# Node tiles moved in parts of 112 and 13 partitions, skip rows stored by SyncE

## The chip, the core and the metric

The kernel runs on one core of a Trainium2 chip, in one launch. The metric is the device time of a plain execution in microseconds (us), the median of the runs. A profile is one further execution, taken with the hardware profiler; its times are those of that execution. Engines: TensorE (PE), VectorE (DVE), ScalarE (ACT), GpSimd (POOL) and SyncE (SP), which only issues transfers here.

## What is computed

The input is x, 6250 nodes of 256 features, with 200,000 edges, sorted by target. A graph attention layer is followed by a mixture of experts, each on a layernormed x and added back to it:

```python
# graph layer, on layernorm(x)
proj = (x @ Wp.T).reshape(-1, H, FO)              # H = 8 heads of FO = 32
scores_src = jnp.sum(proj * a_src, axis=-1)
scores_trg = jnp.sum(proj * a_trg, axis=-1)
s = leaky_relu(scores_src[src] + scores_trg[trg], 0.2)
exp_s = jnp.exp(s - jnp.max(s))
denom = segment_sum(exp_s, trg, N)
attn = exp_s / (denom[trg] + 1e-16)
out = segment_sum(proj[src] * attn[:, :, None], trg, N)
out = out + (x @ Wskip.T).reshape(-1, H, FO)      # the skip rows
out = elu(out.reshape(-1, H * FO) + bias)
# then: softmax router, top 2 of 8 experts, gelu FFN 256 -> 1024 -> 256, weighted sum
```

## The kernel before

The work is done in stages, one `nc.Block` each, and at the end of a block all engines meet: `edge_tables` (indices and keys of the edges), `node_phase`, `edge_phase` (the long one: gathers of projected rows and sums by target), `route_phase`, `expert_phase` and `combine_phase`. The change lies in `node_phase` alone.

`node_phase` (line 316) goes through the 6250 nodes in NT = 50 tiles of NP = 125 nodes, one node per partition, as 25 pairs; u = 0 or 1 is the tile within a pair and picks one of two buffers of everything. For a tile it loads x, layernorms it, turns it, and multiplies it by two weight matrices of 264 columns: the first gives the table row (256 projected values and 8 source scores), stored to `proj_table`, the second the skip row (256 values) and 8 target scores. The skip row with the bias goes to `skip_rows` in HBM. Each of the three transfers of a tile (x in, table row out, skip row out) covers all 125 partitions with about 1 KB each.

Five engines run their own programs, in order, tied by semaphores:

- SP (line 365 to 368) loads x: for pair i and u it waits until `xn` of pair i - 1 is written (`xn_ready`), since `xin` has one buffer per u, and issues one transfer.
- DVE runs `normalize(i + 1)`, then `results(i)`. `normalize` (389) takes for each u the statistics of `xin` (392), the aggregate (396), waits for ACT's square root, then the reciprocal (398) and `xn` (401). `results` (404) writes for each u the skip row `srow` (411), keeps the target scores (413), and takes the running maxima of the table row's scores (417) and of the target scores (419), for which it waits for `trow`. Before it writes `srow` it waits for the stores of the pair before, both `srow_stored` and `trow_stored`.
- PE runs `project(i)`, then `turn(i + 1)`: 16 matmuls of 264 columns (482), then four transposes (470). `project` of a pair waits for the maxima (`dve_out`) of the pair before, since these read its PSUM banks.
- ACT runs `deviations(i + 1)` (506), then for each u `copy_turned(i + 1, u)` (512) and `results(i, u)` (520, the table row), then `store(i, u)` for both u (522): it waits for the table row and the skip row, and issues both stores (526, 527).
- The stage ends when all stores have landed (542 to 544) and DVE has worked out a bound for the edge stage's exponent from the maxima (429 to 447).

`NODE_PARTS` (line 33) is the pair of slices 0 to 112 and 112 to 125. In the kernel before, only `combine_phase` uses it: there every load of `c_y` (1481) and store of `c_total` (1508) goes as two transfers of 112 and 13 partitions. The loads of `xrow` in the expert stage (1254) cover 128 partitions.

Of the kernel before, what the change touches and what calls it, by code (L numbers as in the profile page):

```python
# [30 lines left out]
NP = 125  # L31
NT = N // NP
NODE_PARTS = (slice(0, 112), slice(112, NP))
# [36 lines left out]
def tile(t, n=NP):  # L70

    return bass.ds(t * n, n)


def value_of(engine, count):
# [240 lines left out]
def node_phase(nc, m, bank, x, Wp, a_src, a_trg, Wskip, bias, Wr, br, table, skip_rows):  # L316

    with ExitStack() as ctx:
# [6 lines left out]
        def sems(name, n=2):  # L325
            return [sem(f"{name}{k}") for k in range(n)]
# [7 lines left out]
        xin, xn, xt = sb("xin", [NP, 2, D]), sb("xn", [NP, 2, D]), sb("xt", [P, 2, KD, NP])  # L334
        stats, mv = sb("stats", [NP, 2, 6]), sb("mv", [NP, 2, 2])
        std, rstd = sb("std", [NP, 2]), sb("rstd", [NP, 2])
        trow, srow = sb("trow", [NP, 2, ROW]), sb("srow", [NP, 2, D])
# [5 lines left out]
        x_loaded, norm_step, std_done, xn_ready = (sems(s) for s in ("x_loaded", "norm_step", "std_done", "xn_ready"))  # L343
        xt_psum, xt_ready, projected, trow_ready, srow_ready, dve_out = (sems(s) for s in (
            "xt_psum", "xt_ready", "projected", "trow_ready", "srow_ready", "dve_out"))
        trow_stored, srow_stored = sems("trow_stored"), sems("srow_stored")
# [6 lines left out]
        @block.sync  # L353
        def _(sp):
            for done in m["spent"]:
                sp.sem_clear(done)
            sp.dma_start(wp[:], Wp.rearrange("(c p) d -> p c d", p=P)).then_inc(w_loaded, 16)
            sp.dma_start(wskip[:], Wskip.rearrange("(c p) d -> p c d", p=P)).then_inc(w_loaded, 16)
            with nc.allow_non_contiguous_dma(reason="256 words, once"):
                for k, a in enumerate((a_src, a_trg)):  # L360
                    sp.dma_start(a_cols[:, k, :], a.rearrange("o (c q) f -> (q f) (o c)", c=KD)).then_inc(w_loaded, 16)
            sp.dma_start(bias_b[:], bias.rearrange("(o d) -> o d", o=1).to_broadcast([NP, D])).then_inc(w_loaded, 16)
            sp.dma_start(m["wr"][:], Wr.rearrange("(k p) e -> p k e", p=P)).then_inc(w_loaded, 16)
            sp.dma_start(m["br"][:], br.rearrange("(o e) -> o e", o=1).to_broadcast([NP, NX])).then_inc(w_loaded, 16)
            with sp.Fori(0, NT // 2) as i:
                for u in range(2):
                    sp.wait_ge(xn_ready[u], i)
                    sp.dma_start(xin[:, u, :], x[tile(2 * i + u), :]).then_inc(x_loaded[u], 16)

        @block.vector  # L370
        def _(dve):
            nc.vector.memset(m["st_parts"][:], 0.0)
            nc.vector.memset(a_heads[:], 0.0).then_inc(heads_zero, 1)
            nc.vector.memset(maxima[:], -3e38).then_inc(heads_zero, 1)
            dve.wait_ge(w_loaded, 16 * LOADS)
            dve.wait_ge(heads_zero, 2)

            for k in range(2):
                for c in range(KD):
                    for q in range(P // FO):  # L380
                        at = slice(q * FO, (q + 1) * FO)
                        h = k * H + c * (P // FO) + q
                        nc.vector.tensor_copy(a_heads[at, c, h:h + 1], a_cols[at, k, c:c + 1]).then_inc(heads, 1)
            for k in range(KD):
                dve.wait_ge(w_turned, k + 1)
                for w, b, s in ((w_table, 3 * k, 0), (w_skip, 3 * k + 1, H)):
                    nc.vector.tensor_copy(w[:, k, 0:D], bank[b][:, 0:D]).then_inc(w_ready, 1)
                    nc.vector.tensor_copy(w[:, k, D:ROW], bank[3 * k + 2][:, s:s + H]).then_inc(w_ready, 1)
            def normalize(i):
                for u in range(2):  # L390
                    dve.wait_ge(x_loaded[u], 16 * (i + 1))
                    nc.vector.bn_stats(stats[:, u, :], xin[:, u, :]).then_inc(norm_step[u], 1)
                    after = value_of(dve, 3 * i + 1)
                    dve.wait_ge(begun, 1)
                    dve.wait_ge(norm_step[u], after)
                    nc.vector.bn_aggr(mv[:, u, :], stats[:, u, :]).then_inc(norm_step[u], 1)
                    dve.wait_ge(std_done[u], i + 1)
                    nc.vector.reciprocal(rstd[:, u:u + 1], std[:, u:u + 1]).then_inc(norm_step[u], 1)
                    dve.wait_ge(norm_step[u], 3 * i + 3)
                    dve.wait_ge(xt_psum[u], i)  # L400
                    nc.vector.tensor_scalar(xn[:, u, :], xin[:, u, :], mv[:, u, 0:1], rstd[:, u:u + 1],
                                            ALU.subtract, ALU.mult).then_inc(xn_ready[u], 1)

            def results(i):
                for u in range(2):
                    t = 2 * i + u
                    ps = bank[4 + u]
                    dve.wait_ge(projected[u], i + 1)
                    dve.wait_ge(srow_stored[u], 16 * i)
                    dve.wait_ge(trow_stored[u], 16 * i)  # L410
                    nc.vector.tensor_tensor(srow[:, u, :], ps[0:NP, 0:D], bias_b[:], ALU.add
                                            ).then_inc(srow_ready[u], 1)
                    nc.vector.tensor_copy(st_all[:, bass.ds(t, 1), :].rearrange("p a h -> p (a h)"), ps[0:NP, D:ROW])

                    dve.wait_ge(dve_out[1 - u], 2 * i + 2 * u)
                    dve.wait_ge(trow_ready[u], i + 1)
                    nc.vector.tensor_tensor(maxima[:, 0, :], maxima[:, 0, :], trow[:, u, D:ROW], ALU.max
                                            ).then_inc(dve_out[u], 1)
                    nc.vector.tensor_tensor(maxima[:, 1, :], maxima[:, 1, :], ps[0:NP, D:ROW], ALU.max
                                            ).then_inc(dve_out[u], 1)  # L420

            normalize(0)
            with dve.Fori(0, NT // 2 - 1) as i:
                normalize(i + 1)
                results(i)
            results(NT // 2 - 1)
            dve.wait_ge(dve_out[1], NT)

            nc.vector.tensor_reduce(top[0:NP, :], maxima[:], X, ALU.max).then_inc(max_step, 1)
            parts = [m["st_parts"][0:NP, 0:NT, q * H:(q + 1) * H] for q in range(PARTS)]  # L430
            nc.vector.tensor_copy(parts[0], st_all[:]).then_inc(st_step, 1)
            dve.wait_ge(st_step, 1)
            nc.vector.tensor_tensor(st_rest[:], st_all[:], parts[0], ALU.subtract).then_inc(st_step, 1)
            dve.wait_ge(st_step, 2)
            nc.vector.tensor_copy(parts[1], st_rest[:]).then_inc(st_step, 1)
            dve.wait_ge(st_step, 3)
            nc.vector.tensor_tensor(parts[2], st_rest[:], parts[1], ALU.subtract)
            dve.wait_ge(max_pe, 1)
            nc.vector.tensor_reduce(bound[0:2, 0:1], bank[6][0:2, 0:NP], X, ALU.max).then_inc(max_step, 1)
            dve.wait_ge(max_pe, 2)  # L440
            nc.vector.tensor_copy(bound[:, 1:2], bank[7][:, 0:1]).then_inc(max_step, 1)
            dve.wait_ge(max_step, 3)
            nc.vector.tensor_scalar(top[:, 0:1], bound[:, 1:2], SLOPE, None, ALU.mult).then_inc(max_step, 1)
            dve.wait_ge(max_step, 4)
            nc.vector.tensor_tensor(top[:, 1:2], top[:, 0:1], bound[:, 1:2], ALU.max).then_inc(max_step, 1)
            dve.wait_ge(max_step, 5)
            nc.vector.tensor_scalar(m["neg_bound"][:], top[:, 1:2], -1.0, None, ALU.mult)
# [51 lines left out]
        def _(act):  # L499
# [15 lines left out]
            def results(i, u):  # L515
                t = 2 * i + u
                act.wait_ge(projected[u], i + 1)
                act.wait_ge(trow_stored[u], 16 * i)
                act.wait_ge(dve_out[u], 2 * i)
                nc.scalar.copy(trow[:, u, 0:ROW], bank[2 + u][0:NP, 0:ROW]).then_inc(trow_ready[u], 1)  # L520

            def store(i, u):
                t = 2 * i + u
                act.wait_ge(trow_ready[u], i + 1)
                act.wait_ge(srow_ready[u], i + 1)
                act.dma_start(table[tile(t), :], trow[:, u, :]).then_inc(trow_stored[u], 16)
                act.dma_start(skip_rows[tile(t), :], srow[:, u, :]).then_inc(srow_stored[u], 16)

            deviations(0)
            for u in range(2):  # L530
# [9 lines left out]
                results(NT // 2 - 1, u)  # L540
                store(NT // 2 - 1, u)
            for u in range(2):
                act.wait_ge(trow_stored[u], 16 * (NT // 2))
                act.wait_ge(srow_stored[u], 16 * (NT // 2))


def edge_phase(nc, m, bank, table):
# [986 lines left out]
```

## Time and profile before

| | us |
|---|---|
| plain runs, median of 3 (lowest, highest) | 3241.75 (3241.1, 3244.08) |
| the profiled execution, first to last instruction | 3796.4 |
| of it: edge tables | 0 to 49 |
| node stage | 49 to about 245 |
| edge stage | about 245 to 2830 |
| route, expert and combine stages | 2830 to 3796 |
| busy over the whole: PE, DVE, POOL, ACT | 2122.9, 1956.5, 1821.9, 890.4 |

The profiled execution is longer than the plain ones, so its times are to be compared with one another and not with the median. In a profile, "busy" is the time in which an engine computes. Instructions that only issue a transfer, wait or branch do not count as busy; they stand under the name of the engine with a q (SPq, ACTq). A timeline line gives the start, how long it took, and in brackets how long the engine had been idle and what ended that. The DMA share is the mean busy share of the core's 16 DMA engines. The granted clock is that of TensorE, as a share of full speed.

### The profile page before, as it was taken

How to read it: one execution, taken by the hardware profiler on the slowest of the kernel's cores; microseconds unless marked ns; L12 is line 12 of the kernel's file. 1: busy time of each engine (PE TensorE's matmuls, PEld its weight loads, DVE VectorE, ACT ScalarE, POOL GpSimd, SP SyncE). 2: the span in 40 equal slices, each digit the busy share in tenths (PEclk: the TensorE clock that was granted, in tenths of full speed). 3: DMA queues.
4: the chain of work that ended last, by engine and by line, in shares of the span. 5: the costliest groups of instructions: out<-in, count | busy, mean ns of one | idle time of the engine just before them, and what ended most of it. 6: DMA issues, size and time to landing. Idle time of an engine off the chain costs nothing. (4 is left out here: it accounts for less than half of the span.)

```text
span 3796.4 us, 46157 instructions
## 1 busy us (share of the span) xinstructions
PE 2122.9 (56%) x12432; PEld 1788.7 (47%) x12433; DVE 1956.5 (52%) x5386; ACT 890.4 (23%) x2271; POOL 1821.9 (48%) x2025
## 2 busy tenths in 40 slices
PE   3755454544545554545455455444543359999990
PEld 3434343433434443434334334333433359999990
DVE  6545444444444444444444444444458746666654
ACT  1221111111111111111111111111114435555540
POOL 1026655656556656656565565655635722222110
PEclk7976767677777667677677776776765579999995
DMA  1333322323233333323333333322324442222116
GB/s 54 113 96 84 86 80 81 85 78 85 80 81 83 86 83 85 84 81 83 81 84 81 81 83 83 85 80 80 85 63 144 117 118 65 68 90 67 44 44 207
DMA packets 163652, 326.51 MB, mean 86 GB/s; under 512 B 41487, under 2 KB 95742, under 8 KB 163628
## 3 DMA queue, kind: packets, MB, share of 16 engines
q0 software_dynamic: 98560, 256.53, 24.7%
q1 hardware_dynamic: 45528, 50.33, 4.4%
q10 hardware_dynamic: 19540, 19.40, 1.6%
q8 instruction: 7, 0.11, 0.0%
q14 instruction: 17, 0.14, 0.0%
HBM read 278.03 MB, written 47.99 MB: 86 GB/s over the span
## 5 line engine op out<-in xcount | busy, mean ns | idle before, releaser
L626 POOL DMA_INDIRECT rows<-proj_table,idx x1568 | 1492.1, 952 | 1028.6 <-DVE weighed L741 612.9
L670 PE MATMUL banks<-weighed,onehot 128*128 128x264 f32 x3136 | 1147.8, 528 | 1293.5 <-DVE weighed L741 1232.4
L670 PEld LDWEIGHTS banks<-weighed,onehot 128*128 128x128 f32 x3136 | 783.1, 263 | 1475.0 <-issue 1312.5
L725 DVE TENSOR_REDUCE target<-banks 128x32 f32<-128x96 f32 x393 | 100.6, 256 | 1193.0 <-remote 1108.5
L741 DVE TENSOR_TENSOR weighed<-rows,banks 128x1024 f32<-128x1024 f32 x392 | 474.5, 1211 | 0.0
L845 ACT ACTIVATE banks<-score,neg_bound 128x32 f32<-128x32 f32 x392 | 114.1, 291 | 1387.8 <-DVE score L734 1069.5
L840 ACT CAST onehot_t<-banks 128x512 bf16<-128x512 f32 x395 | 228.2, 578 | 764.3 <-remote 740.0
L1441 POOL DMA_INDIRECT results_by_token<-yrow,goes_to x104 | 109.1, 1049 | 478.2 <-DVE yrow L1389 350.7
L707 DVE TENSOR_TENSOR onehot<-banks,key_tab 128x512 f32<-128x512 f32 x397 | 270.9, 683 | 0.0
L1328 ACT ACTIVATE hid<-banks,params 128x256 f32<-128x256 f32 x416 | 197.9, 477 | 267.5 <-PE banks L1284 261.1
L1284 PE MATMUL banks<-f_xth,w1h 128*128 128x256 f32 x832 | 236.4, 284 | 27.2 <-ACT hid L1328 14.9
L1377 DVE TENSOR_TENSOR hidl<-hid,hidh 128x256 fp32r<-128x256 f32 x416 | 169.9, 424 | 149.6 <-ACT hidh L1322 138.0
L1284 PE MATMUL banks<-f_xtl,w1h 128*128 128x256 f32 x832 | 234.4, 282 | 0.0
L1284 PE MATMUL banks<-f_xth,w1l 128*128 128x256 f32 x832 | 234.3, 282 | 0.0
L649 PEld LDWEIGHTS banks<-ident,onehot 128*128 128x128 bf16 x1584 | 150.6, 117 | 102.6 <-issue 48.2
L649 PE MATMUL banks<-ident,onehot 128*128 128x128 bf16 x1584 | 184.7, 250 | 3.8 <-DVE onehot L707 2.7
L1183 POOL DMA_INDIRECT tokens_by_expert<-r_xn,slot x100 | 130.5, 1305 | 103.8 <-issue 96.4
L1284 PEld LDWEIGHTS banks<-f_xth,w1h 128*128 128x128 f32 x832 | 158.4, 190 | 31.1 <-ACT hid L1328 16.4
L1297 PE MATMUL banks<-w2h,hidh 128*128 128x256 f32 x832 | 170.5, 286 | 0.0
L1297 PE MATMUL banks<-w2l,hidh 128*128 128x256 f32 x832 | 166.1, 281 | 0.0
L1297 PE MATMUL banks<-w2h,hidl 128*128 128x256 f32 x832 | 165.9, 281 | 0.0
L1322 ACT CAST hidh<-hid 128x256 fp32r<-128x256 f32 x416 | 161.2, 401 | 0.0
(236 smaller groups left out, 2901.1 us busy)
## 6 DMA issues: line engine op xcount, KB each, us to landing
rows<-proj_table,idx POOLq DMA_INDIRECT x1568
w_raw<-in_L_ffn_W_dram POOLq DMA_DIRECT2D x16, 1024.0 KB
xrow<-tokens_by_expert SPq DMA_DIRECT2D x106, 128.5 KB
c_y<-results_by_token SPq DMA_DIRECT2D x10, 1120.0 KB
proj_table<-trow ACTq DMA_DIRECT2D x50, 128.9 KB
xin<-in_x_dram SPq DMA_DIRECT2D x50, 125.0 KB
skip_rows<-srow ACTq DMA_DIRECT2D x50, 125.0 KB
r_skin<-skip_rows SPq DMA_DIRECT2D x10, 625.0 KB
```

The costliest lines, as they stand in the source:

```text
L626: nc.gpsimd.indirect_dma_start(rows[k][:, i, :], None, table, bass.IndirectOffsetOnAxis(ap=idx[pair][:, col:col + 1], axis=0)).then_inc(ga ...
L649: mm = nc.tensor.matmul(turn_bank[s % 2][:, i * P:(i + 1) * P], onehot16[s % ROUND][:, i, :], ident16[:], start=True, stop=True)
L670: mm = nc.tensor.matmul(acc_bank[u // 2 % 2][:, 0:ROW], onehot[u][:, i, :], weighed[:, k * SET + i, :], start=(u % 2 == 0 and i == 0), sto ...
L707: nc.vector.tensor_tensor(onehot[s % ROUND][:], node_row[s % 2].unsqueeze(1).to_broadcast(shape), m["key_tab"][:, bass.ds(ROUND * SET * it ...
L741: nc.vector.tensor_tensor(weighed[:, k * SET:(k + 1) * SET, 0:D].rearrange("p s (h f) -> p s h f", h=H), rows[k][:, :, 0:D].rearrange("p s ...
L840: nc.scalar.copy(onehot_t[s % BUF][:], turn_bank[s % 2][:]).then_inc(turn_copied[s % BUF], 1)
L1183: nc.gpsimd.indirect_dma_start(xg, bass.IndirectOffsetOnAxis(ap=slot[b][:, 2 * u + k:2 * u + k + 1], axis=0), xn[b][:, u, k, :], None).the ...
L1284: mm = nc.tensor.matmul(h_bank[j % HB][:, 0:TOK], w[:, s, k, at], v[:, k, :], start=(k == 0 and n == 0), stop=(k == KD - 1 and n == 2))
L1297: mm = nc.tensor.matmul(y_bank[h][:, 0:D], v[:, j, h * P:(h + 1) * P], w[:, s, j, :], start=(j == 0 and n == 0), stop=(j == JH - 1 and n = ...
L1322: nc.scalar.copy(hidh[:, j, :], hid[:, j, :]).then_inc(hid_high, 1)
L1328: nc.scalar.activation(hid[:, j, :], h_bank[j % HB][:, 0:TOK], ACT.Gelu, bias=params[:, s, B1 + j:B1 + j + 1]).then_inc(h_ready[j % HB], 1)
L1377: nc.vector.tensor_tensor(hidl[:, j, :], hid[:, j, :], hidh[:, j, :].bitcast(F32), ALU.subtract).then_inc(hid_low, 1)
```

## The change

In the node stage each load of x, each store of a table row and each store of a skip row becomes two transfers, of 112 and of 13 partitions. The counts that wait for them double. SP now issues the stores of the skip rows: its program is the load of pair 0, then for each i the load of pair i + 1 and the store of pair i, then the last store. ACT issues the stores of the table rows alone, and no longer waits for the skip row.

```diff
--- before.py
+++ after.py
@@ -72,6 +72,11 @@
     return bass.ds(t * n, n)
 
 
+def part_of(t, part):
+
+    return bass.ds(t * NP + part.start, part.stop - part.start)
+
+
 def value_of(engine, count):
 
     return engine.snap(engine.to_reg(count))
@@ -362,10 +367,26 @@
             sp.dma_start(bias_b[:], bias.rearrange("(o d) -> o d", o=1).to_broadcast([NP, D])).then_inc(w_loaded, 16)
             sp.dma_start(m["wr"][:], Wr.rearrange("(k p) e -> p k e", p=P)).then_inc(w_loaded, 16)
             sp.dma_start(m["br"][:], br.rearrange("(o e) -> o e", o=1).to_broadcast([NP, NX])).then_inc(w_loaded, 16)
-            with sp.Fori(0, NT // 2) as i:
+
+            def load(i):
                 for u in range(2):
                     sp.wait_ge(xn_ready[u], i)
-                    sp.dma_start(xin[:, u, :], x[tile(2 * i + u), :]).then_inc(x_loaded[u], 16)
+                    for part in NODE_PARTS:
+                        sp.dma_start(xin[part, u, :], x[part_of(2 * i + u, part), :]).then_inc(x_loaded[u], 16)
+
+            def store(i):
+                for u in range(2):
+                    sp.wait_ge(srow_ready[u], i + 1)
+                    for part in NODE_PARTS:
+                        sp.dma_start(skip_rows[part_of(2 * i + u, part), :], srow[part, u, :]).then_inc(srow_stored[u], 16)
+
+            load(0)
+            with sp.Fori(0, NT // 2 - 1) as i:
+                load(i + 1)
+                store(i)
+            store(NT // 2 - 1)
+            for u in range(2):
+                sp.wait_ge(srow_stored[u], 16 * len(NODE_PARTS) * (NT // 2))
 
         @block.vector
         def _(dve):
@@ -388,7 +409,7 @@
                     nc.vector.tensor_copy(w[:, k, D:ROW], bank[3 * k + 2][:, s:s + H]).then_inc(w_ready, 1)
             def normalize(i):
                 for u in range(2):
-                    dve.wait_ge(x_loaded[u], 16 * (i + 1))
+                    dve.wait_ge(x_loaded[u], 16 * len(NODE_PARTS) * (i + 1))
                     nc.vector.bn_stats(stats[:, u, :], xin[:, u, :]).then_inc(norm_step[u], 1)
                     after = value_of(dve, 3 * i + 1)
                     dve.wait_ge(begun, 1)
@@ -406,8 +427,8 @@
                     t = 2 * i + u
                     ps = bank[4 + u]
                     dve.wait_ge(projected[u], i + 1)
-                    dve.wait_ge(srow_stored[u], 16 * i)
-                    dve.wait_ge(trow_stored[u], 16 * i)
+                    dve.wait_ge(srow_stored[u], 16 * len(NODE_PARTS) * i)
+                    dve.wait_ge(trow_stored[u], 16 * len(NODE_PARTS) * i)
                     nc.vector.tensor_tensor(srow[:, u, :], ps[0:NP, 0:D], bias_b[:], ALU.add
                                             ).then_inc(srow_ready[u], 1)
                     nc.vector.tensor_copy(st_all[:, bass.ds(t, 1), :].rearrange("p a h -> p (a h)"), ps[0:NP, D:ROW])
@@ -515,16 +536,15 @@
             def results(i, u):
                 t = 2 * i + u
                 act.wait_ge(projected[u], i + 1)
-                act.wait_ge(trow_stored[u], 16 * i)
+                act.wait_ge(trow_stored[u], 16 * len(NODE_PARTS) * i)
                 act.wait_ge(dve_out[u], 2 * i)
                 nc.scalar.copy(trow[:, u, 0:ROW], bank[2 + u][0:NP, 0:ROW]).then_inc(trow_ready[u], 1)
 
             def store(i, u):
                 t = 2 * i + u
                 act.wait_ge(trow_ready[u], i + 1)
-                act.wait_ge(srow_ready[u], i + 1)
-                act.dma_start(table[tile(t), :], trow[:, u, :]).then_inc(trow_stored[u], 16)
-                act.dma_start(skip_rows[tile(t), :], srow[:, u, :]).then_inc(srow_stored[u], 16)
+                for part in NODE_PARTS:
+                    act.dma_start(table[part_of(t, part), :], trow[part, u, :]).then_inc(trow_stored[u], 16)
 
             deviations(0)
             for u in range(2):
@@ -540,8 +560,7 @@
                 results(NT // 2 - 1, u)
                 store(NT // 2 - 1, u)
             for u in range(2):
-                act.wait_ge(trow_stored[u], 16 * (NT // 2))
-                act.wait_ge(srow_stored[u], 16 * (NT // 2))
+                act.wait_ge(trow_stored[u], 16 * len(NODE_PARTS) * (NT // 2))
 
 
 def edge_phase(nc, m, bank, table):
```

## Rows read from the trace of the kernel before

**Rows 1.** The page's first line: the profiled execution.

```profile
span 3796.4 us, 46157 instructions
```

**Rows 2.** Windows: stretch, length; busy PE, PEld, DVE, ACT, POOL; clock, DMA share, GB/s.

```profile
75.00:220.00 145.00, 104.72 (x423) 70.14 (x422) 74.49 (x336) 39.51 (x126) 0.00 (x0) 0.98 0.33 111
232.00:2830.00 2598.00, 1289.06 (x6317) 1006.63 (x6316) 1229.85 (x3183) 426.65 (x1185) 1532.72 (x1764) 0.71 0.31 82
3720.00:3796.00 76.00, 0.00 (x0) 0.00 (x0) 41.36 (x100) 0.00 (x0) 0.00 (x0) 0.50 0.83 253
```

**Rows 3.** DMA view, 75 to 220 us: packets; each queue's MB and share of 16 engines.

```profile
DMA packets 16218, 16.14 MB, mean 111 GB/s; under 512 B 621, under 2 KB 16218, under 8 KB 16218
q10 hardware_dynamic: 10920, 10.92, 23.0%
q1 hardware_dynamic: 5298, 5.22, 10.4%
```

**Rows 4.** Timeline: statistics of pair 2 and of pair 24, u = 0.

```profile
75.44 0.43 DVE L392 BATCH_NORM_STATS2 stats<-xin 125x6 f32<-125x256 f32 x1 [0.21 <-issue]
...
228.31 0.43 DVE L392 BATCH_NORM_STATS2 stats<-xin 125x6 f32<-125x256 f32 x1 [0.40 <-DMA xin<-in_x_dram]
```

**Rows 5.** Waits, 75 to 220 us: total us, times, longest.

```profile
ACT std L506 <- DVE mv L396: 80.8, 42, 3.2
DVE srow L411 <- DMA skip_rows<-srow: 37.5, 24, 2.4
...
ACT trow L520 <- DMA proj_table<-trow: 11.5, 21, 0.8
DVE stats L392 <- DMA xin<-in_x_dram: 8.2, 20, 0.5
```

**Rows 6.** Timeline of pair 0 on DVE, and the load of pair 1.

```profile
63.27 0.43 DVE L392 BATCH_NORM_STATS2 stats<-xin 125x6 f32<-125x256 f32 x1
64.55 0.41 DVE L401 TENSOR_SCALAR xn<-xin,mv,rstd 125x256 f32<-125x256 f32 x1
64.88 0.42 DVE L392 BATCH_NORM_STATS2 stats<-xin 125x6 f32<-125x256 f32 x1
...
65.15 1.85 SPq L368 DMA_DIRECT2D xin<-in_x_dram  x2
...
66.14 0.41 DVE L401 TENSOR_SCALAR xn<-xin,mv,rstd 125x256 f32<-125x256 f32 x1
...
68.06 0.43 DVE L392 BATCH_NORM_STATS2 stats<-xin 125x6 f32<-125x256 f32 x1 [1.51 <-DMA xin<-in_x_dram]
```

**Rows 7.** SP's issues of the combine and expert stage: timelines, one line by tile.

```profile
3733.86 0.85 SPq L1481 DMA_DIRECT2D c_y<-results_by_token  x2
...
3093.94 0.91 SPq L1254 DMA_DIRECT2D xrow<-tokens_by_expert  x2
...
L1254 SPq DMA_DIRECT2D xrow<-tokens_by_expert x106: 332/333/474, 3053.0 to 3696.8; - x106
```

**Rows 8.** Timeline of a steady pair: ACT's loop and its issues.

```profile
145.53 0.29 ACT L506 ACTIVATE std<-mv,ln_eps 125x1 f32<-125x1 f32 x1 [2.50 <-DVE mv L396]
...
149.59 0.38 ACT L520 COPY trow<-banks 125x264 f32<-125x264 f32 x1 [0.63 <-DMA proj_table<-trow]
...
149.82 0.27 ACTq L526 DMA_DIRECT2D proj_table<-trow  x1
...
150.24 0.27 ACTq L527 DMA_DIRECT2D skip_rows<-srow  x1
```

**Rows 9.** SP's loop by its line: ns min/median/max, first and last start.

```profile
L365 SPq COMPARE_BRANCH  x25: 44/45/45, 54.0 to 225.3; - x25
```

**Rows 10.** Timeline: the first results on DVE.

```profile
74.42 0.17 DVE L417 TENSOR_TENSOR maxima<-maxima,trow 125x8 f32<-125x8 f32 x1 [2.20 <-ACT trow L520]
...
74.58 0.42 DVE L411 TENSOR_TENSOR srow<-banks,bias_b 125x256 f32<-125x256 f32 x1
```

**Rows 11.** Timeline: DVE's last maxima of the node stage.

```profile
240.41 0.15 DVE L419 TENSOR_TENSOR maxima<-maxima,banks 125x8 f32<-125x8 f32 x1
```

**Rows 12.** Timeline of PE: four matmuls at the lower clock.

```profile
218.88 2.00 PE L482 MATMUL banks<-w_table,xt 128*125 128x264 f32 x4 [0.32 <-DVE maxima L419]
```

## The prediction

> **What bounds the kernel now.** I read the windows by stage first, then the DMA view of the node stage, then its waits, then its timeline. All timings are of one profiled execution of 3796.4 us [rows 1]; the median of the plain runs is 3241.75 us. That gap of 17% is large, and no view splits it by stage. The node stage has no GpSimd work at all [rows 2], so I take its costs at full size and let a scaled copy (3241.75/3796.4 = 0.854) widen the range.
>
> The change touches one stage only: node tiles, from the first statistics at 63.27 us to about 244 us, behind which all engines meet before the edge stage. In its steady part no engine is full: of 145 us PE is busy 104.72, DVE 74.49, ACT 39.51 [rows 2]. The DMA share is 0.33, flat. That is the number to see. The DMA view gives 16218 packets that took 23.0% + 10.4% = 33.4% of 16 engines' 145 us, 775 us in all or 47.8 ns each, which is 5.34 engines' worth [rows 3]. A pair of tiles takes 6.95 us: the statistics of pair 2 start at 75.44 and those of pair 24 at 228.31, 152.87 us for 22 pairs [rows 4]. So a pair has 777 packets: 750 rows (six transfers of 125) and some thirty small writes. If 125 rows go to five engines, each has 6 x 25 = 150 rows a pair, 7.2 us of packet time at 47.8 ns (neighbours overlap a little), against a pair of 6.95. Five engines would be full and eleven empty. The waits agree: DVE's skip row waits for the store of the row before it (37.5 us), ACT's table row for its store (11.5), the statistics for x (8.2) [rows 5]. In the stage of 112 and 13 rows, the combine stage, the share is 0.83 and 253 GB/s [rows 2], which five engines couldn't show.
>
> The Trainium skill ("DMA: Bandwidth & Descriptors", "Why a DMA increments its semaphore by 16 and not by 1") has a transfer run on the largest number of engines up to 16 that divides its slowest dimension: 5 for 125 rows, 16 for 112, 13 for 13. The share of 0.33 agrees.
>
> **The split, priced.** The same 37 us of packets per pair over 16 engines is 2.3 us an engine, so the present bound goes. A quiet load of x, issued at 65.15, let DVE start at 68.06 [rows 6]: 2.91 us, of which 25 x 47.8 ns = 1.19 are its rows. With one row per engine the second part would land 2.91 - 1.19 + 0.05 = 1.77 us after its own issue starts; with 25 rows' time kept it would be 2.9, the upper end. The price is issuing. Two parts on SP take 0.85 us from the first start to the second end in the combine stage, and two 16-engine loads of the expert stage 0.91; one instruction of the latter takes 0.333 [rows 7]. That is a start-to-start step of 0.52 to 0.58, where now one issue follows another by 150.24 - 149.82 = 0.42 [rows 8]. I take 0.52, since those are the same parts on the same queue. Per pair there are now 12 issues for 6.
>
> **ACT.** Its four 125-row issues a pair become four of the table rows alone. Its own loop runs from the deviation at 145.53 to the table row at 149.59, less the 0.63 that this waited for a DMA, plus the row's 0.38: 3.81 us [rows 8]. Four issues by at most 0.58 add 2.3, the loop's end 0.3: 6.4 us. ACT has room as soon as the pair takes longer than that. With the skip stores left on it, eight issues would make it 8.7, so the move to SP buys ACT 2.3 us.
>
> **SP, where the time goes.** This is the step that decides. Before, SP's program held loads only: the load of pair i+2 was issued as soon as xn of pair i+1 was written (0.19 us after xn's end: 64.55 + 0.41, issue at 65.15 [rows 6]) and landed behind DVE's results of pair i. Now store(i) is queued between load(i+1) and load(i+2). DVE's order is normalize(i+1), results(i), normalize(i+2). Store(i) waits for the skip rows, which results(i) writes; load(i+2) stands behind it; normalize(i+2) is DVE's very next work. Nothing of the load is hidden any more. From R, the end of the skip row of u = 0, in us:
> - first store part starts at R + 0.19, the fourth three steps of 0.52 later at 1.75 and ends at 2.08 (the skip row of u = 1 is ready at about R + 0.6, before the third);
> - SP's loop end (its branch takes 0.044 [rows 9]) and the next wait: 0.3 estimated, between 0.11 and 0.45. Load part one starts 0.16 later at 2.54, part two at 3.06;
> - landed and seen by DVE: + 1.77 + 0.02 = 4.85;
> - normalize of both tiles: 63.27 to 66.14 + 0.41 = 3.28 [rows 6], reached at 8.13; the load of u = 1 is two steps behind (1.04), and is wanted 1.61 behind (64.88 less 63.27), so it is hidden;
> - the skip row of u = 0: 0.1 + 0.42, R' = R + 8.65.
> The pair takes 8.65 us where it took 6.95: + 1.70. Who waits behind DVE's new wait: ACT's deviations (80.8 us already [rows 5]) and PE's transposes of pair i+2. PE does project(i+1) under it, so they cost nothing themselves. DMA has 2.3 us in 8.65.
>
> Bounds of the pair: with the present step 0.42, the short loop end and a landing of 1.7 it is 8.0; with 0.58, 0.45 and a landing of 2.3 (stores just ahead of the load) about 9.5.
>
> **Head and tail.** The first results wait 2.20 us for ACT's table row, whatever DMA does [rows 10]; the skip row of u = 1 ends at 74.58 + 0.42 = 75.0 [rows 10]. SP then issues its two store parts (75.19, 75.71, end 76.04), the loop 0.3, the load (76.50, 77.02), landing 78.8: pair 2 starts at 78.8 where it was 75.44, + 3.4. Then 22 pairs by 1.70 = + 37.4. At the end, pair 24's last maxima stand 240.41 + 0.15 - 228.31 = 12.25 us behind its statistics [rows 4, 11]; without full DMA engines I get 9.9 (normalize 3.3, project 4.4 and one table store of 2.2 us before the last row can be written), - 2.4. Sum + 38.4 us, all on the path that ends the stage, since the edge stage starts only when every engine is through. 3241.75 + 38.4 = 3280.
>
> **Rivals.**
> 1. *The clock falls and PE becomes the bound* (slower still). PE is busy 5.0 us a pair now at a granted clock of 0.98 [rows 2], that is at 2.4 GHz. In a pair of 8.65 its share is under 0.6, with a gap of some 3 us ahead of the transposes; in the edge stage with PE busy by halves the clock is 0.71 [rows 2]. At 1.2 GHz four matmuls take 2.00 us [rows 12], so project costs 8.0, and with transpose 0.66, copy 0.37, table row 0.38, maxima 0.25 and the hand-overs 0.1 the loop is about 9.8: 22 x 2.85 + 1 = + 64, 3305 us. Against it: project(i+1) starts at about R + 0.3 and is done at R + 4.3, and the transposes need xn at R + 6.5, so 2.2 us of slack swallow a short spell at the low clock. 0.08.
> 2. *The loads are not held* (faster). If the DMA engines were all that mattered and the load still came in time, ACT's 6.4 us would set the pair: 22 x -0.55 - 2.4 = - 14.5, 3227 us. It decides at one place: SP would have to reach load(i+2) before the skip rows of pair i are written, or the load's way (4.85 us from R) would have to be under some 2.6. The program's order speaks against the first and the landing of 1.77 plus five issue steps against the second. 0.05.
> 3. *The parts do not spread*: both run on the engines that have the 125 rows now. Then the landing keeps its rows' 1.19 us, with little waiting, and the pair is 8.65 + 1.14 = 9.8: + 64, 3305 us. The share of 0.83 in the combine stage is against it [rows 2]. 0.03. A rule of the Trainium skill speaks against this change ("DMA: Bandwidth & Descriptors", "Rules for kernel authors"): two transfers to disjoint partition halves serialize, since both halves are spread over all 16 engines anyway, so one should be used. No run here shows it for parts of unequal size; by that rule the split gains no DMA time and the outcome is rival 3.
> 4. *No change within 0.2%*: the pair would have to stay at 7.2 or less, so some 1.4 us of the sum must be missing; I see no row for it. 0.03.
>
> **How the numbers follow.** The forecast (pair of 8.0 to 9.5) has 0.81; its own range is 3265 (22 x 1.05 + 3 - 2.4 = + 24) to 3299 (+ 57). If the plain runs go through the stage in 0.854 of the profiled time, the low end is + 20, 3262. To hold 8 in 10 with the slower rivals' near side I give 3261 to 3303. A measurement of this kernel can tell about 0.2% (6.5 us) from no change. Slower: 0.81 + 0.08 + 0.03 = 0.92; same 0.03; faster 0.05.
>
> **What would show it.** In the profile after: DVE's statistics wait about 3.8 us per pair for the DMA of x (0.4 now), and no skip row waits for a store; SP's queue waits for the skip row, no longer for xn; the pair is 8.65 us and the node stage some 38 us longer; the DMA share of the stage falls to about 0.27; the GB/s of its slices from 111 to about 90; ACT issues no skip rows and its table row waits for no store; the clock in the stage drops below 0.98 with PE still waiting for xn. If the statistics wait under 2 us, the SP step is wrong; if PE's matmuls are what the maxima follow, rival 1 holds; if the share per packet time goes up with the landing at 3 us, rival 3. The later stages should keep their lengths.

## The result, and the profile after

| | before | changed |
|---|---|---|
| plain runs, median (lowest, highest), us | 3241.45 (3241.1, 3244.08) | 3275.15 (3272.99, 3276.89) |
| ratio to before, 95% interval | | 1.0097 (1.0085 to 1.0109) |
| a profiled execution, us | 3238.7 (second profile) | 3271.4 |
| statistics of pair 2 to pair 24, per pair, us | 6.95 | 8.50 |
| first statistics of the stage to the edge stage's first index copy, us | 183.3 | 216.1 |
| edge stage, us | 2032.7 (second profile) | 2033.5 |
| route, expert and combine stage, us | 960.8 | 960.1 |

The change costs 34 us, 1%, all of it in the node stage.

The first profile of the kernel before, on which the prediction was made, was of an execution whose edge stage took 2589 us. A second one (the run `e0_before_again` below) has 2033 there, as have the changed kernel and all the experiments, and its whole span is 3238.7 us. So the gap of 17% between profile and plain runs had nothing to do with the node stage: that stage's pair is 6.95 us in one and 6.92 in the other.

The page of the changed kernel begins:

```profile
span 3271.4 us, 46539 instructions
```

The window that answers to the first of [rows 2], with the same columns:

```profile
75.00:220.00 145.00, 102.32 (x337) 72.53 (x336) 59.06 (x272) 30.11 (x102) 0.00 (x0) 0.79 0.31 92
```

In the same 145 us there are 337 matmul records for 423, DVE is busy 59 us for 74, and the granted clock is 0.79 for 0.98. The engines do the same work at a slower pace. The waits of the engines from 90 to 260 us (20 pairs; total us, times, longest):

```profile
ACT std L527 <- DVE mv L417: 119.3, 40, 4.8
DVE stats L413 <- DMA xin<-in_x_dram: 71.6, 20, 3.8
PEld banks L491 <- DVE xn L422: 54.6, 34, 2.8
```

SP's own waits in the same stretch:

```profile
SPq L381 <- DVE srow L432: 79.4, 20, 4.1
```

Against [rows 5]: the waits of the skip row and the table row for their stores are gone, and the wait of the statistics for x has grown from 0.4 to 3.6 us a pair. It is once a pair (20 times), for the first tile; the second tile's x is always there. SP, which waited for xn before, now waits for the skip row. One period in the timeline, from statistics to statistics (start, length):

```profile
152.39 0.43 DVE L413 BATCH_NORM_STATS2 stats<-xin 125x6 f32<-125x256 f32 x1 [3.52 <-DMA xin<-in_x_dram]
...
155.25 0.41 DVE L422 TENSOR_SCALAR xn<-xin,mv,rstd 125x256 f32<-125x256 f32 x1
155.58 0.42 DVE L432 TENSOR_TENSOR srow<-banks,bias_b 125x256 f32<-125x256 f32 x1
...
156.17 1.91 SPq L381 DMA_DIRECT2D skip_rows<-srow  x4
...
158.62 1.91 SPq L375 DMA_DIRECT2D xin<-in_x_dram  x4
...
160.79 0.43 DVE L413 BATCH_NORM_STATS2 stats<-xin 125x6 f32<-125x256 f32 x1 [3.61 <-DMA xin<-in_x_dram]
```

This is the loop that the prediction drew: R = 156.00, the stores' first part 0.17 later, the load's first part at R + 2.62, the statistics at R + 4.79. Four issues in 1.91 us are a step of about 0.53.

One sign of the prediction failed: the DMA share of the stage was to fall to about 0.27, and it is 0.31. The DMA view of 90 to 260 us shows why:

```profile
DMA packets 18484, 15.53 MB, mean 91 GB/s; under 512 B 3483, under 2 KB 18484, under 8 KB 18484
```

At 750 rows a pair these are 20.0 pairs, so there are 174 packets under 512 B a pair where [rows 3] has 30. For each of a pair's six tiles moved (loads and stores) that is 29.0, which is 16 + 13, for 5.0 before. If every engine that takes part in a transfer closes it with one small packet, the counts say that 125 rows went to five engines and the two parts to 16 and 13. No view lists the engines one by one, so this is a reading of counts; e4 and e7 below test it by time.

### The profile page after: what moved, and what is told of

Its sections match the earlier page's. It is cut to its first block and busy times, and to the rows that moved or that the text cites. A ratio compares the mean times of both kernels' runs of the same rounds, so it can differ in the third digit from the quotient of the medians.

```text
span 3271.4 us, 46539 instructions
## 1 busy us (share of the span) xinstructions
PE 2102.7 (64%) x12432; PEld 1771.9 (54%) x12433; DVE 1936.6 (59%) x5386; ACT 858.1 (26%) x2271; POOL 1817.0 (56%) x2025
## 5 line engine op out<-in xcount | busy, mean ns | idle before, releaser
L689 PE MATMUL banks<-weighed,onehot 128*128 128x264 f32 x3136 | 1091.7, 507 | 779.9 <-DVE weighed L760 779.9
L689 PEld LDWEIGHTS banks<-weighed,onehot 128*128 128x128 f32 x3136 | 740.3, 248 | 956.2 <-issue 807.4
L750 DVE TENSOR_TENSOR raw_score<-rows,target 128x32 f32<-128x32 f32 x392 | 75.3, 192 | 766.0 <-DMA rows<-proj_table,idx 766.0
L633 POOL COPY idx<-src_tab 128x8 int32 x196 | 39.6, 202 | 265.2 <-issue 264.3
```

The costliest lines, as they stand in the source:

```text
L689: mm = nc.tensor.matmul(acc_bank[u // 2 % 2][:, 0:ROW], onehot[u][:, i, :], weighed[:, k * SET + i, :], start=(u % 2 == 0 and i == 0), sto ...
```

## The experiments

The theory: the kernel before was bound by five full DMA engines; the split frees them, but SP's new order puts each load of x behind the skip rows of the pair before, and that exposed path (four issues, loop end, two issues, landing) is longer than what the split gained. Its rivals: the doubled number of issues, the landing of two parts, or the lower clock cost the time.

All pair lengths below are read alike, from the timeline: the start of pair 24's first statistics less that of pair 2's, divided by 22. Medians of plain runs; the kernel before had 3242.3 us beside e1 to e4 and 3240.1 beside e0 and e5 to e7.

| kernel | parts | stores of skip rows | pair, us | granted clock, DMA share, 100 to 190 us | median, us (ratio, 95%) |
|---|---|---|---|---|---|
| before | 125 | ACT | 6.92, 6.95 | 1.00, 0.34 | |
| changed | 112 + 13 | SP, ahead of the next load | 8.50 | 0.80, 0.30 | 3275.2 (1.0085 to 1.0109) |
| e1 | 112 + 13 | ACT | 7.56 | 0.91, 0.35 | 3254.8 (1.0026 to 1.0054) |
| e2 | 125 | SP, ahead of the next load | 12.70 | 0.73, 0.21 | 3373.5 (1.0386 to 1.0421) |
| e3 | 112 + 13 | SP, behind the next load | 5.62 | 1.00, 0.47 | 3207.6 (0.9876 to 0.9909) |
| e4 | 125 | SP, behind the next load | 7.11 | 0.92, 0.33 | 3242.8 (0.9989 to 1.0008) |
| e5 | 112 + 13, table rows by pairs | SP, behind the next load | 5.13 | 1.00, 0.52 | 3193.7 (0.9838 to 0.9871) |
| e6 | 112 + 13 | SP, interleaved with the load | 7.77 | 0.87, 0.34 | 3255.2 (1.0031 to 1.0064) |
| e7 | 124 + 1 | SP, behind the next load | 8.77 | 0.89, 0.27 | 3285.0 (1.0121 to 1.0155) |

**e3: SP's order alone.** From the changed kernel:

```diff
             load(0)
-            with sp.Fori(0, NT // 2 - 1) as i:
-                load(i + 1)
+            load(1)
+            with sp.Fori(0, NT // 2 - 2) as i:
+                load(i + 2)
                 store(i)
+            store(NT // 2 - 2)
             store(NT // 2 - 1)
```

> The changed kernel with one change of SyncE's order: load(i+2) ahead of store(i), so that a load waits for the normalized rows alone. My theory: the whole loss was the held load; now ScalarE's loop of 6.25 us or TensorE's of about 6 sets the pair, 22 x -0.7 - 2 = -17: 3225 us (3220 to 3236, the upper end if low clock spells cost TensorE). Statistics wait under 0.5 us a pair for x. Rival (the twelve issues, the landing of two parts or the lower clock cost the time): stays above 3260 us.

Measured: pair 5.62 us, 3207.6 us, 1.1% faster than the kernel before and 68 us faster than the changed one, with the same twelve issues, the same parts and the same bytes. That rules out the issues, the parts and the landing as the cause of the loss. It is better than expected by 18 us, mainly because I had ScalarE's loop too long (below). Waits of e3, 100 to 190 us, 16 pairs: no wait for x is left, nor for a store. This is the top and the bottom of the list:

```profile
ACT std L529 <- DVE mv L419: 52.5, 33, 1.9
DVE rstd L421 <- ACT std L529: 21.9, 33, 1.0
...
DVE stats L415 <- issue: 3.0, 16, 0.2
```

**e4: the same order, whole transfers.** e3 with one part of 125 in the node stage (`WHOLE_TILE = (slice(0, NP),)` for `NODE_PARTS`).

> As e3 in SyncE's order, but with whole transfers of 125 rows. My theory: five DMA engines are full (150 rows each a pair), so the pair stays at 6.9 us with a DMA share of 0.33 and the kernel at 3241 us within 4. Rival (the transfers' engines were not the bound of the kernel before, ScalarE's or VectorE's chain was): as fast as e3 or faster, since it issues half as many transfers.

Measured: pair 7.11, ratio 0.9999. The window from 100 to 190 us:

```profile
100.00:190.00 90.00, 67.23 (x255) 46.98 (x256) 45.49 (x202) 24.03 (x75) 0.00 (x0) 0.92 0.33 109
```

Two of the waits in it:

```profile
DVE srow L435 <- DMA skip_rows<-srow: 19.0, 11, 2.9
...
ACT trow L544 <- DMA proj_table<-trow: 12.7, 15, 1.2
```

The DMA share stays at 0.33 and the waits for the stores are back. Beside e3 this prices the split by itself, in an order that holds nothing: 1.49 us a pair, 35 us in all.

**e7: another cut.** e3 with `UNEVEN_PARTS = (slice(0, 124), slice(124, NP))` in the node stage.

> e3 with the cut at 124 and not at 112: as many issues, the same bytes, but parts of 124 and 1. If a transfer's rows go to as many engines as divide its partitions (4 for 124), four engines have 6 x 31 = 186 rows a pair, at 0.046 us 8.4 to 8.7 us: the pair is about 8.5, the DMA share 0.25 to 0.27, the kernel 3265 to 3275 us. Rival (any split spreads the rows, or the split helps by its halves' overlap and not by the divisor): 3207 us as e3.

Measured: pair 8.77, 3285.0 us, 10 us above the forecast's range. Its pairs take 8.2 to 8.8 us in the first half of the stage and 8.7 to 9.1 in the second, for which no run gives a reason. The window:

```profile
100.00:190.00 90.00, 59.86 (x214) 40.66 (x212) 38.96 (x170) 19.39 (x62) 0.00 (x0) 0.89 0.27 91
```

The longest of its waits:

```profile
DVE srow L435 <- DMA proj_table<-trow: 35.7, 21, 2.7
```

A split is not enough; the size of the part decides, by 77 us between 112 + 13 and 124 + 1. The share of 0.27 is 4.3 engines' worth, where whole tiles have 0.33, 5.3 engines' worth. Four engines with 31 rows a transfer would have 186 rows a pair; over 8.77 us that is 47 ns a row, and 150 rows over 6.95 us are 46. The packets under 512 B are 318 in these 90 us, 5.0 for each tile moved, as 4 + 1. All of this agrees with the rule by which the trace of before was read (the Trainium skill, "DMA: Bandwidth & Descriptors", "Why a DMA increments its semaphore by 16 and not by 1"): 124 goes to 4 engines, 125 to 5. The Trainium skill's advice against two transfers to partition halves ("DMA: Bandwidth & Descriptors", "Rules for kernel authors") has its reason in halves that are both spread over all 16 engines. This tile, whole, is not, and the measurement decides against the advice here: cut at 112 the pair went from 7.11 to 5.62 us (e4, e3) and the DMA share from 0.33 to 0.47, 7.5 engines' worth.

**e1: the split alone.** The stores of the skip rows go back to ACT, in two parts; SP only loads.

```diff
                 act.wait_ge(trow_ready[u], i + 1)
+                act.wait_ge(srow_ready[u], i + 1)
                 for part in NODE_PARTS:
                     act.dma_start(table[part_of(t, part), :], trow[part, u, :]).then_inc(trow_stored[u], 16)
+                for part in NODE_PARTS:
+                    act.dma_start(skip_rows[part_of(t, part), :], srow[part, u, :]).then_inc(srow_stored[u], 16)
```

> The split alone: all transfers in two parts, ScalarE still issues both stores, SyncE only loads. My theory: the loads are hidden again, but ScalarE's loop becomes the bound: 3.8 us of work and waits, eight issues of 0.53 and a loop end of 0.34 make a pair of 8.4 us where it was 6.95, 22 x 1.45 = +32: 3273 us, up to 3280 if the clock falls. Rival (the only loss is the load held behind the stores on SyncE): the pair goes to some 6.3 us and the kernel to 3225 to 3235 us.

Measured: pair 7.56, 3254.8 us: slower than before, as the theory has it and the rival has not, but by 12 us and not 32. One loop of ACT:

```profile
153.51 0.29 ACT L517 ACTIVATE std<-mv,ln_eps 125x1 f32<-125x1 f32 x1 [3.81 <-issue]
...
157.07 0.38 ACT L531 COPY trow<-banks 125x264 f32<-125x264 f32 x1
157.11 0.81 ACTq L538 DMA_DIRECT2D proj_table<-trow  x2
...
160.12 0.81 ACTq L540 DMA_DIRECT2D skip_rows<-srow  x2
...
161.26 0.29 ACT L517 ACTIVATE std<-mv,ln_eps 125x1 f32<-125x1 f32 x1 [3.81 <-issue]
```

ACT is the bound: before its first deviation it stands 3.81 us on nothing but issuing. My sum failed in two terms. The issue of the first table row starts at 157.11, beside the copy of the second tile's row and not behind it, which saves 0.4; and the step on ACT is 0.49 (0.81 for two issues of 0.32), not 0.53, which saves 0.3. So the eight issues of the split are paid on ACT, and the move to SP was needed for the gain: what e1 loses to e3, 1.94 us a pair, are four issues of 0.49.

**e2: the move alone.** The changed kernel with one part of 125 in the node stage.

> The move alone: whole transfers of 125 rows, SyncE issues load(i+1), then the skip stores of pair i. My theory: the load stands behind the skip rows as in the changed kernel, with two issues of 0.42 for four of 0.53, but on five engines that are already full of the stores ahead of it, so it lands 4 to 5 us after its issue and not 2: pair 9.5 to 11 us, 3300 to 3330 us. Rival (the loss comes from the doubled number of issues and not from the order): 3241 us within 5, as before.

Measured: pair 12.70, 3373.5 us, 4% slower; the theory's side, but well beyond its range. The load of one pair:

```profile
150.31 0.17 DVE L439 TENSOR_TENSOR maxima<-maxima,trow 125x8 f32<-125x8 f32 x1 [0.56 <-ACT trow L542]
150.38 0.27 ACTq L548 DMA_DIRECT2D proj_table<-trow  x1
...
150.67 1.17 SPq L376 DMA_DIRECT2D xin<-in_x_dram  x2
...
158.31 0.43 DVE L414 BATCH_NORM_STATS2 stats<-xin 125x6 f32<-125x256 f32 x1 [7.76 <-DMA xin<-in_x_dram]
```

The load takes 7.64 us from its issue to the statistics. I had counted the skip stores ahead of it and forgotten ACT's table stores, issued at the same moment. As an estimate, with four stores and its own rows, 5 x 25 x 47.8 ns = 6.0 us on the same five engines, plus the 1.7 of a quiet landing, the sum is 7.7. So the split is worth far more in the changed kernel's order (4.2 us a pair, e2 against changed) than in e3's (1.5).

**e6: a dose of the hold.** The changed kernel with SP's loop body as follows (loads of pairs 0 and 1 ahead of it):

```diff
-                load(i + 1)
-                store(i)
+                for u in range(2):
+                    store(i, u)
+                    load(i + 2, u)
```

> The changed kernel with SyncE's order store(i, u = 0), load(i+2, u = 0), store(i, u = 1), load(i+2, u = 1): the load is still behind skip rows, but behind one tile's and not two. My theory prices the held load by its steps: two issues of 0.53 fewer ahead of it, but the load of u = 1 is then about 0.5 late, so the pair goes from 8.50 to 7.4 or 7.5 us: 22 x -1.05 = -23, 3250 to 3254 us. Rival (it matters only that a load waits for skip rows at all, or the order is not the cause): 3270 us or more; or if only the last store mattered, 3210.

Measured: pair 7.77, 3255.2 us, near the expected price and far from both rivals.

```profile
155.83 0.88 SPq L379 DMA_DIRECT2D skip_rows<-srow  x2
...
156.97 0.88 SPq L374 DMA_DIRECT2D xin<-in_x_dram  x2
...
159.73 0.43 DVE L416 BATCH_NORM_STATS2 stats<-xin 125x6 f32<-125x256 f32 x1 [2.66 <-DMA xin<-in_x_dram]
```

The load is issued 1.14 us after the first store, where it is 2.45 in the changed kernel, so 1.31 was taken off the path; the pair gave back 0.73. The rest went into the landing: 2.76 us from the load's issue to the statistics, for 2.17 in the changed kernel. The load is now issued while ACT's table stores go out. That they are what delays it is the likely reading, but I did not test it.

**e5: what binds next.** e3, with the table rows of both tiles in one transfer per part:

```diff
+                rows = table[bass.ds(i * 2 * NP, 2 * NP), :].rearrange("(u p) d -> p u d", u=2)
                 for part in NODE_PARTS:
-                    act.dma_start(table[part_of(t, part), :], trow[part, u, :]).then_inc(trow_stored[u], 16)
+                    act.dma_start(rows[part], trow[part, :, :]).then_inc(trow_stored[0], 16)
```

> e3 with the table rows of both tiles of a pair stored by one transfer of 112 partitions and one of 13, two rows each: two issues on ScalarE for four. My theory: ScalarE's loop (3.3 us, four issues of 0.49, loop end 0.3 = 5.6) sets e3's pair; with two issues it is 4.6, and TensorE's loop (project 3.6, turn 0.4, table row 0.8, maxima and hand-overs 0.5 = 5.3) or VectorE's is next: pair 5.2 to 5.4, 3198 to 3204 us. Rival (ScalarE's issues were not the bound of e3): 3207 us, no change.

Measured: pair 5.13, 3193.7 us, 1.5% faster than the kernel before, the fastest here, and 4 us below the forecast's range. Two lines show that e3 was on ACT's issues, both from the same place of the loop. The timeline of e3:

```profile
154.30 0.29 ACT L529 ACTIVATE std<-mv,ln_eps 125x1 f32<-125x1 f32 x1 [1.90 <-DVE mv L419]
```

The timeline of e5:

```profile
151.83 0.29 ACT L529 ACTIVATE std<-mv,ln_eps 125x1 f32<-125x1 f32 x1 [1.40 <-DVE mv L419]
```

The window of e5:

```profile
100.00:190.00 90.00, 78.97 (x355) 60.27 (x353) 62.24 (x280) 31.91 (x104) 0.00 (x0) 1.00 0.52 153
```

In e3 that deviation starts at 154.30 though its aggregate was done at 153.65; in e5 the gap is 0.16. PE is then busy 4.5 us of a pair of 5.13; whether its loop or VectorE's sets e5's pair was not tested.

**e0: the kernel before, profiled again.**

> The kernel before, once more, for its profile. The first profile of it had an edge stage of 2589 us where those of the changed kernel and of the four experiments have 2033 to 2034. If that was a peculiarity of one profiled execution, this one has an edge stage of 2033 to 2035 us and a span of about 3240 us, with the pair at 6.95 us as in the first. If the kernel before really runs its edge stage longer under the profiler, it is 2589 again.

Measured: edge stage 2032.7 us, span 3238.7, pair 6.92. The longer edge stage belonged to that one execution. In it, this window answers to the second of [rows 2], where 2598 us had a DMA share of 0.31 and a clock of 0.71:

```profile
245.00:2278.00 2033.00, 1260.78 (x6300) 981.57 (x6300) 1212.00 (x3161) 394.65 (x1181) 1527.75 (x1764) 0.79 0.39 104
```

## Why the prediction was right

The forecast was 3280 us; the plain runs gave 3275.2. In the order of its steps:

- *Five full engines bound the stage.* Right. e4 (with the loads out of the way, whole transfers stay at 0.33 and 7.11 us, where the split runs at 5.62) and e7 (slower than e4 by 8.77/7.11 = 1.23, where the rows per engine go by 186/150 = 1.24) show it. That the packets stay 37 us a pair was wrong: the closing ones make it 42 (share 0.31 for the 0.27 forecast), which cost nothing here, since the engines were no longer the bound.
- *The issue step.* 0.52 on SP: measured 0.53. On ACT 0.49 to 0.57, where I bounded it by 0.58.
- *ACT's loop of 6.4 us.* Too long by 0.8: e3 runs at 5.62, bound by it. The sum put the issues behind the second table row's copy, but they start beside it. It did not matter for the changed kernel, where ACT waits, but it made the rival "the loads are not held" too mild: 3227 forecast, 3207.6 measured (e3).
- *SP holds the load.* Right, and shown by e3 and e6. Term by term from R: the load's issue at 2.54, measured 2.62; the statistics at 4.85, measured 4.79; normalize 3.28, measured 155.25 + 0.41 - 152.39 = 3.27. The hand-over to the skip row was mis-sized: I gave 0.1, but the row starts 0.08 before the end of xn as the profile draws it. The period shown is 8.40 for 8.65; the mean of the 22 is 8.50. Over all of them every step of the loop keeps its length within 0.02 us but one: from the issue of the load to the statistics it takes 2.13 to 2.40, 2.26 in the mean, for 2.31 forecast. So 8.50 is 8.65 with + 0.09 ahead of the load, - 0.05 in the landing and - 0.19 in the hand-over. In every other pair PE starts its project at the lower clock (four matmuls in 2.12 us for 1.15) and ACT's last table store goes out 0.32 us ahead of the load and not 0.70; the landing is 2.30 in the mean of these pairs and 2.22 in that of the others. Whether the later stores delay the load was not tested.
- *Head and tail.* Head + 3.4 forecast, + 2.0 measured (14.16 us from pair 0 to pair 2, for 12.17). PE's first project left the lower clock sooner (its first three groups of four matmuls took 2.06, 1.33 and 1.05 us, for 2.06, 1.97 and 1.83), so the first table row ended 9.7 us after the first statistics and not 11.0. No run shows that the change has a part in it: over the ten profiles it is 9.7 to 11.3, and two of the kernels with whole transfers (e2, e4) have 9.7 and 9.8. So these 1.4 us of the head are chance. Tail - 2.4 forecast up to the last maxima, - 2.5 measured (9.75 us for 12.25). A further 0.9, which the sum has no term for, fell away between these and the first index copy of the edge stage (5.2 for 6.1). With 22 x 1.55 = + 34.1 the sum is + 32.7, the difference of the two stages (216.1 - 183.3) but for rounding. Pair (3.3 us over the 22), head (1.4) and tail (1.0) all came out shorter than forecast, 5.7 us in the profiles and 5.0 in the plain runs.
- *The clock.* The granted clock fell to 0.79 as the first rival had it, but PE did not become the bound: in the changed kernel it still waits for xn nearly everywhere, 2.6 to 2.8 us where the project ran at the full clock (2.4 GHz), and 0.1 to 0.3 or not at all where it started at the lower one (1.2 GHz). So the slack, put at 2.2 us, just holds one such project.
- *The scaling by 0.854* rested on not knowing where the gap lay: it was in the edge stage (e0). It widened the range at the low end for no reason.

## What to carry to other kernels

When an issue moves to another engine's queue, write out that queue's new order and ask for each transfer behind the moved one what it now waits for: here a prefetch came to stand behind a store whose data DVE writes just before it needs the prefetch, and 34 us were lost where the same edit with two lines swapped gains 35. Count rows per DMA engine before bytes; a flat DMA share of 0.33 with waits for transfers was a full resource here, and the cut at 112 freed it where one at 124 made it worse. Then add the issue time of the added transfers to each issuing engine's loop, since that is the next bound (0.5 us a transfer here).

## What was not expected of the hardware

The order of SP and the spread of the rows multiply. Holding the load costs 2.9 us a pair with spread transfers (8.50 against 5.62) and 5.6 with whole ones (12.70 against 7.11). The load of 125 KB that goes out beside four whole stores takes 7.6 us to the statistics (e2); the sum there, an estimate, puts this down to the rows of all four ahead of it.

A transfer of 13 rows costs its issuing queue as much as one of 112: 0.32 to 0.34 us on SP and 0.32 to 0.38 on ACT in the changed kernel, the same span for both sizes, against 0.26 to 0.31 for whole tiles in the kernel before. It is not the cutting that makes an issue dearer: the parts of 124 rows in e7 take 0.25 to 0.28.
